# First block's convolution folded into TensorE products, and Mamba's states summed by an accumulating DMA

## What was changed

In the state-space block the convolution moves into the products. At the start VectorE multiplies the input weights by each of the four taps (`TAPS`). A token chunk of 128 then meets 512 channels in five products that accumulate in one PSUM bank: one for the bias, from three bfloat16 parts, and four whose token columns are shifted by 0 to 3. The result is already in token order, so the copies, the four passes of VectorE and the turns go; one SiLU takes it from PSUM. The two halves of the channels are scanned in `Y_ORDER`, mixed with the inputs of the other half.

In Mamba the identity products go. `YSUM` in SBUF starts as u*D; GpSimd issues one DMA per state that adds the 128x1024 product into it (512 KB), with two alternating source buffers. The banks so freed hold two broadcasts of B and C each. The taps lie in the expert weights' ring, whose first load therefore waits for the last such product. The lists in `RUNS`, the fixed order of the two streams, are new as well.

```diff
 (TensorE, state-space block)
-                        pe.matmul(bank(s, b % 2), win(b), XT[s][:, PAD:PAD + T], start=True, stop=True)\
-                            .then_inc(l0_u[s], 1)
...
-                        for c in range(NC):
-                            last = pe.transpose(bank4(s, 2 + j % 2)[:, c, :], CV[s][:, j % 2, c * P:(c + 1) * P], ident)
-                        last.then_inc(l0_xt[s], 1)
...
+                    out = bank(s, U_BANKS[i])
+                    pe.matmul(out, SM[:, 0:1].broadcast_to([96, P]), BPARTS[:, h * T:(h + 1) * T], start=True, stop=False)
+                    for t in range(4):
+                        last = pe.matmul(out, XT[s][:, c * P + t:c * P + t + P], TAPS[:, t, h * T:(h + 1) * T],
+                                         start=False, stop=(t == 3))
+                    last.then_inc(l0_u[s], 1)
 (VectorE, state-space block)
-                    conv(s, b % 2, lambda t: ("conv0_w", 4 * b + t), ("conv0_b", b)).then_inc(l0_cv[s], 1)
+                    dve.tensor_tensor(TAPS[:, :, cols], TAPS[:, :, cols],
+                                      w("l0_in", h * T, T).unsqueeze(1).broadcast_to([P, 4, T]), ALU.mult)\
+                        .then_inc(taps_ready, 1)
 (ScalarE, state-space block)
-                        act.activation(UP[s][:, b % 2, PAD:PAD + T], bank(s, b % 2), ACT.Copy).then_inc(l0_up[s], 1)
...
-                        act.activation(BIG2[s][:, :, (j % 4) * P:(j % 4 + 1) * P], bank4(s, 2 + j % 2), ACT.Copy)\
-                            .then_inc(l0_xc[s], 1)
...
-                        act.activation(CV[s][:, b % 2, :], CV[s][:, b % 2, :], ACT.Silu).then_inc(l0_sl[s], 1)
+                    act.activation(BIG2[s][:, c, :], bank(s, U_BANKS[i]), ACT.Silu).then_inc(l0_sl[s], 1)
 (TensorE, Mamba)
-                    for j in range(2):
-                        pe.matmul(bank(s, j), ident, BIG2[s][:, 2 + j, :], start=(n == 0), stop=(n == NM - 1))\
-                            .then_inc(m_ya[s], 1)
 (GpSimd, Mamba)
+            def add_state(s, n):
+                yield
+                pool.wait_ge(m_scan[s], m_scan.at(s, 4 * n + 3))
+                if n:
+                    pool.wait_ge(summed[s % NS], state_added(s, n - 1))
+                pool.dma_start(YSUM[s], YC[s][n % 2], accum_op=ALU.add).then_inc(summed[s % NS], 16)
...
                     pool.tensor_tensor(BIG2[s][:, 1, :], BIG1[s][:, 3, :], BSB[s], ALU.mult).then_inc(m_d1[s], 1)
+                    if n:
+                        yield from add_state(s, n - 1)
+                yield from add_state(s, NM - 1)
 (VectorE, Mamba)
-                    if n:
-                        dve.wait_ge(m_ya[s], m_ya.at(s, 2 * n - 1))
-                    dve.tensor_tensor(BIG2[s][:, 2:4, :], UP[s][:, :, PAD:PAD + T],
-                                      bank(s, 3).unsqueeze(1).broadcast_to([P, 2, T]), ALU.mult).then_inc(m_scan[s], 1)
+                    if n >= 2:
+                        dve.wait_ge(summed[s % NS], 16 * (s // NS * NM + n - 1))
+                    dve.tensor_tensor(YC[s][n % 2], UP[s][:, :, PAD:PAD + T],
+                                      bank(s, 2 + n % 2).unsqueeze(1).broadcast_to([P, 2, T]), ALU.mult)\
+                        .then_inc(m_scan[s], 1)
```

More of the change, by code:

```diff
@@ L99 @@
           "w11", "y1", "w12", "w13", "w14", "w15", "y2", "w16", "w17", "w18", "w19", "y3", "w20", "w21", "w22", "y4", "y5"]
+U_ORDER = ((0, 0), (0, 1), (0, 2), (0, 3), (1, 3), (1, 2), (1, 1), (1, 0))
+U_BANKS = (0, 1, 2, 3, 2, 0, 2, 3)
+Y_ORDER = ((0, 3), (0, 2), (0, 1), (0, 0), (1, 3), (1, 2), (1, 1), (1, 0))
+Y_BANKS = (0, 1, 3, 1, 0, 1, 2, 3)
 GROUPS_AT = {1: (2, 3), 5: (4,), 10: (5,)}
@@ L110 @@
     "pe": [
[10 rows of a table removed]
-    "act": [
[8 rows of a table removed]
-    "dve": [
[11 rows of a table removed]
[10 rows of a table added]
+    "act": [
[7 rows of a table added]
+    "dve": [
[9 rows of a table added]
     "pool": [
-        1, 2, 1, 1, 2, 1, 1, 1, 2, 2, 4, 1, 2, 1, 3, 1, 2, 1, 3, 1, 2, 2, 1, 1, 1, 8, 2, 2, 11, 1, 6, 1, 1,
-        2, 5, 1, 2, 1, 3, 1, 3, 1, 3, 1, 1, 28, 18, 17, 1, 1, 2, 1, 1, 2, 1, 1, 18, 19, 16, 16],
+        1, 1, 1, 1, 1, 1, 4, 1, 10, 1, 5, 1, 2, 1, 9, 1, 3, 1, 1, 1, 2, 4, 1, 2, 1, 14, 1, 8, 1, 1, 1, 1, 1,
+        1, 22, 1, 9, 1, 1, 1, 1, 1, 10, 1, 3, 2, 3, 46, 18, 17, 1, 1, 3, 3, 1, 1, 18, 19, 16, 16],
     "sp": [
-        1, 1, 32, 2, 3, 33, 34, 8, 1, 7, 1, 3, 1, 19],
+        1, 1, 33, 2, 2, 33, 34, 8, 1, 5, 1, 4, 1, 20],
 }
@@ L182, in expert_loads, with network @@
     return order
-def network(nc, x_d, w_d, p_d, c_d, sel_d, a_d, e1_d, e3_d, r8_d, xs_d, ys_d, out_d, layers=NLAYERS):
+def network(nc, x_d, w_d, p_d, c_d, sel_d, t_d, cb_d, a_d, e1_d, e3_d, r8_d, xs_d, ys_d, out_d, layers=NLAYERS):
     ctx = ExitStack()
@@ L209, in network @@
         KEY = [sb(f"key{s}", [P, NKEY]) for s in range(NS)] * ROUNDS
+        flat_ring = ring[:, :, :].rearrange("p k n -> p (k n)")
+        TAPS = flat_ring[:, 0:4 * DI].rearrange("p (t n) -> p t n", t=4)
+        BIAS = [flat_ring[0:96, 4 * DI + k * DI:5 * DI + k * DI] for k in range(2)]
+        BPARTS = flat_ring[0:96, 6 * DI:6 * DI + DI // 2].bitcast(BF16)
         XN = [KEY[s][:, 0:T].rearrange("p (c n) -> p c n", c=NC) for s in range(NB)]
+        YSUM = [KEY[s][:, T:3 * T].rearrange("p (j n) -> p j n", j=2) for s in range(NB)]
+        YC = [[BIG2[s][:, 2:4, :], MT[s][:, 0:2 * T].rearrange("p (j n) -> p j n", j=2)] for s in range(NB)]
+        BSB = [XT[s][:, PAD:PAD + T] for s in range(NB)]
         PARTS = sb("qkv_parts", [P, 2, 3, T], F32R)
@@ L281, in network, with G @@
         general_ended = sem("general_ended")
+        general_sems = []
+        def G(name, total):
+            sems = [sem(f"g_{name}_stream{s}") for s in range(NS)]
+            general_sems.extend(sems)
+            return Signal(sems, 0, total, lambda r: 0)
+        g_up, g_cv, g_xc = G("up", 8), G("cv", 8), G("xc", 8)
+        taps_in = sem("in_taps")
+        taps_ready = sem("taps_ready")
         stored = sem("stored")
@@ L291, in network @@
         ys_out = [[sem(f"ys_out{s}_{g}") for g in range(2)] for s in range(NS)]
+        summed = [sem(f"states_summed_stream{s}") for s in range(NS)]
         setup_pool = sem("setup_pool")
@@ L342, in network @@
         l0_u = S("pe", 8)
-        l0_xt = S("pe", 8)
         l0_y = S("pe", 8)
@@ L348, in network @@
         l0_zs = S("act", 8)
-        l0_up = S("act", 8)
         l0_sl = S("act", 8)
-        l0_xc = S("act", 8)
         l0_yn = S("act", 8)
@@ L354, in network @@
         l0_mt = S("dve", 4)
-        l0_cv = S("dve", 8)
         l0_yg = S("dve", 8)
@@ L378, in network @@
         m_bc = S("pe", 2 * NM)
-        m_ya = S("pe", 2 * NM)
         m_o = S("pe", 1)
@@ L387, in network @@
         m_cv = S("dve", 2)
-        m_mix = S("dve", 5)
+        m_mix = S("dve", 4)
         m_scan = S("dve", 4 * NM)
@@ L526, in first_block_general @@
                 eng.sem_clear(general_ended)
-                for x in (*stage_sems.values(), dve_own, act_own, g_dma, g_row, g_ps, g_sum):
+                for x in (*stage_sems.values(), *general_sems, dve_own, act_own, g_dma, g_row, g_ps, g_sum):
                     eng.sem_clear(x)
@@ L546, in _ @@
             sp.dma_start(W[:, cuts[0]:cuts[1]], w_d[:, cuts[0]:cuts[1]]).then_inc(wsem[0], 16)
+            sp.dma_start(flat_ring[:, 0:4 * DI], t_d).then_inc(taps_in, 16)
+            sp.dma_start(BIAS[0], cb_d).then_inc(taps_in, 16)
             sp.dma_start(R8[:], r8_d).then_inc(in_sem["r8"], 16)
@@ L571, in layer @@
                                 sp.wait_ge(g.eb[s], g.eb.at(s, 0))
+                            if q == 0:
+                                for i in range(NB):
+                                    sp.wait_ge(l0_u[i], l0_u.at(i, -1))
                             if q >= RING:
@@ L633, in state_space, with state_added @@
                 return layer
+            def state_added(s, n):
+                return 16 * (s // NS * NM + n + 1)
+            def add_state(s, n):
[4 more added lines that the diff above has]
+                pool.dma_start(YSUM[s], YC[s][n % 2], accum_op=ALU.add).then_inc(summed[s % NS], 16)
             def mamba(s):
@@ L644, in mamba @@
                         pool.wait_ge(m_scan[s], m_scan.at(s, 4 * n - 2))
-                    pool.tensor_tensor(BIG2[s][:, 1, :], BIG1[s][:, 3, :], MT[s][:, 0:T], ALU.mult).then_inc(m_d1[s], 1)
+                    pool.tensor_tensor(BIG2[s][:, 1, :], BIG1[s][:, 3, :], BSB[s], ALU.mult).then_inc(m_d1[s], 1)
+                    if n:
+                        yield from add_state(s, n - 1)
+                yield from add_state(s, NM - 1)
             def plain(layer):
@@ L738, in state_space, with gated_input @@
             def state_space(general):
-                def conv_block(s, b):
+                def gated_input(s, i):
+                    h, c = U_ORDER[i]
                     yield
[L741 to L744, removed]
```

(200 more changed lines are left out.)

## The program it belongs to

```python
# layer 0, per sequence: 512 tokens, 128 -> 1024 channels
xc = (x @ in_proj_w.T)[..., :1024]          # z, B and C are the other columns
y  = conv1d(xc over time, conv_w, 4 taps, depthwise, causal)
xh = silu(y + conv_b)
yssd = _ssd_scan(xh, B, C, A_param)         # as masked products over chunks of 128 tokens
yg = yssd * silu(z)
out = layernorm(yg) @ out_proj_w.T

# layer 2 (Mamba), after its own projection, convolution and softplus
dA  = exp(dt * A)                           # for each of 16 states n
dBu = (dt * u) * B_n
h_t = dA_t * h_(t-1) + dBu_t                # scan over time
y   = sum over n of h * C_n + u * D
out = (y * silu(z)) @ W_out
```

## Baseline

| | before |
|---|---|
| median of 3 runs, us (range) | 1456.59 (1453.21 to 1458.61) |
| profiled execution, us | 1457.64 |
| span of the profile, us | 1455.8 |
| TensorE matmul busy, us (share) | 1101.5 (76%) |
| VectorE busy, us (share) | 889.0 (61%) |
| ScalarE busy, us (share) | 620.3 (43%) |
| GpSimd busy, us (share) | 280.7 (19%) |

### One profiled run, no edit

How to read it: one execution, slowest core, us unless ns; L and a number is a source line. 1 busy time by engine, 2 the same in 40 slices (tenths; PEclk the granted TensorE clock), 3 DMA queues, 4 the chain that set the end, 5 groups by cost and what they waited for, 6 DMA issues and landing times.

```text
span 1455.8 us, 14697 instructions
## 1 busy us (share of the span) xinstructions
PE 1101.5 (76%) x4840; PEld 698.1 (48%) x4840; DVE 889.0 (61%) x1891; ACT 620.3 (43%) x1161; POOL 280.7 (19%) x257
## 2 busy tenths in 40 slices
PE   0988757677788577657873798989899899868591
PEld 0545512233354234424663674545555547757591
DVE  4587689987866788988850363734626524443342
ACT  1542376426624773255941443262443326323130
POOL 1200112322102112235216004000000040041204
PEclk9999876878997689858996799989999799888796
DMA  9000000000000000013554651000000026358582
GB/s 362 8 0 1 1 0 1 0 0 0 1 0 1 0 0 0 1 46 102 167 181 127 210 168 35 1 0 0 1 1 0 1 77 201 118 178 283 181 285 77
DMA packets 46466, 102.52 MB, mean 70 GB/s; under 512 B 4648, under 2 KB 30384, under 8 KB 45744
## 3 DMA queue, kind: packets, MB, share of 16 engines
q1 hardware_dynamic: 41712, 88.25, 18.7%
q0 software_dynamic: 4096, 8.40, 1.9%
q10 hardware_dynamic: 576, 4.87, 0.8%
HBM read 87.21 MB, written 14.29 MB: 70 GB/s over the span
## 4 chain that ended last, share of the span: by engine, by line
PE 42%; DVE 12%; ACT 8%; issue 7%; DMA 6%; another core or an unknown queue 4%; POOL 4%; SPq 1%; POOLq 0%; DVEq 0%; ACTq 0%
PE ps L1688 6%; PE ps L1792 5%; PE ps L1854 5%; DMA expert_ring<-in_e_dram 4%; PE ps L1523 3%; PE ps L1824 3%; PE ps L1575 3%; PE ps L1764 2%; DVE up L1279 2%; DVE big L1286 2%; PE ps L1812 2%; PE ps L1892 1%; PE ps L1705 1%; POOL slots_dram L664 1%
## 5 line engine op out<-in xcount | busy, mean ns | idle before, releaser
L1792 PE MATMUL ps<-big,expert_ring 128*128 128x128 f32 x1104 | 156.3, 294 | 60.6 <-DMA expert_ring<-in_e_dram 31.1
L1792 PEld LDWEIGHTS ps<-big,expert_ring 128*128 128x128 f32 x1104 | 143.5, 205 | 73.2 <-DMA expert_ring<-in_e_dram 36.4
L1279 DVE TENSOR_TENSOR_SCAN up<-cv,big 128x512 f32<-128x512 f32 x128 | 160.8, 1296 | 14.9 <-ACT cv L852 12.7
L608 POOL TENSOR_TENSOR rstd<-ve,nhalf 128x4 f32<-128x4 f32 (+1 forms) x40 | 44.9, 1124 | 639.8 <-DVE ve L1060 498.4
L1688 PE MATMUL ps<-big,consts 128*128 128x512 f32 x256 | 159.9, 759 | 0.0
L645 POOL TENSOR_TENSOR big<-big,mt 128x512 f32<-128x512 f32 x64 | 88.3, 1382 | 305.8 <-ACT mt L845 176.5
L1854 PE MATMUL ps<-big,weights 128*128 128x512 f32 x256 | 118.2, 606 | 5.9 <-DVE big L1448 5.2
L1705 PE MATMUL ps<-q,row_pick 96*128 96x512 bf16 x128 | 56.0, 454 | 86.9 <-DVE big L1286 69.5
L1764 PE MATMUL ps<-expert_ring,big 128*128 128x128 f32 x736 | 105.4, 290 | 8.5 <-ACT big L898 6.0
L1396 DVE SCALAR_TENSOR_TENSOR big<-ps,expert_ring,key 128x128 f32<-128x128 f32 x184 | 51.9, 345 | 91.2 <-PE ps L1792 45.9
L1764 PEld LDWEIGHTS ps<-expert_ring,big 128*128 128x128 f32 x736 | 96.7, 204 | 13.6 <-ACT big L898 9.3
(11 more groups left out here) (247 smaller groups left out, 1929.9 us busy)
## 6 DMA issues: line engine op xcount, KB each, us to landing
expert_ring<-in_e_dram SPq DMA_DIRECT2D x46, 836.0 KB
expert_ring<-in_e_dram SPq DMA_DIRECT2D x46, 578.0 KB
big<-slots_dram SPq DMA_DIRECT2D x20, 256.0 KB, 3.8
results_dram<-mt SPq DMA_DIRECT2D x20, 256.0 KB, 5.3
weights<-in_w_dram ACTq DMA_DIRECT2D x1, 3072.0 KB, 18.6
slots_dram<-big SPq DMA_DIRECT2D x2, 1024.0 KB, 18.3
weights<-in_w_dram SPq DMA_DIRECT2D x1, 1600.0 KB, 12.3
big<-in_sel_dram SPq DMA_DIRECT2D x1, 1024.0 KB, 6.6
```

Source lines behind the costliest of these rows:

```text
L1279: dve.tensor_tensor_scan(UP[s][:, j, PAD:PAD + T], CV[s][:, j, :], BIG2[s][:, j, :], 0.0, ALU.mult, ALU.add).then_inc(m_scan[s], 1)
L1792: last = pe.matmul(bank4(s, r if m else b % 2)[:, k, :], ring[:, q % RING, r * T + k * P:r * T + (k + 1) * P], XGT[s][:, b // 4 % 4, b % 4 ...
```

## On the chip

Run time went up by 1.1%.

The changed kernel takes 1474.72 us (median of 10 runs, 1464.37 to 1482.99), the kernel before 1458.58 us (10 runs, 1453.21 to 1463.03): a ratio of 1.0114, 95% interval 1.0086 to 1.0142. It is slower by about 16 us. The profiled execution took 1475.31 us.

A forecast was written before the change was run, and what follows sets the result against it. From 36 to 655 us no engine was held full throughout, but each in turn (VectorE 80%, TensorE 74% busy). From about 100 us by VectorE and 10 to 80 by TensorE it took 65: 1390 us, between 1335 and 1442.

The forecast's parts named there:

- what the work taken off VectorE was held to be worth: 36 to 655 us: 83 us less VectorE work shortens the stretch by about 100 us; 65 us taken.
- What the change takes off the engines: State-space block and Mamba: VectorE loses about 95 us and gets back about 12; TensorE loses about 5 to 60 net.
- The added tap products: State-space block on TensorE: 32 groups of eight records at 0.43 to 0.67 us each, 110 to 170 us.
- The step from busy time to the end: 36 to 655 us: at VectorE's 80% share about 100 us shorter, by TensorE's account 10 to 80.
- vanish under the other stream's Mamba: State-space blocks, heavier on TensorE: one stream's block can run under the other's Mamba if the new order staggers them.
- The sum by DMA: Mamba: stays hidden if one transfer lands in less than a step, some 8 us per stream.
- The rival in the prediction: Mamba: transfers of 10 us or more set the steps' pace, about 1500 us; chance of slower 0.14.
- Nothing behind 800 us changes: The program behind 800 us: no change in time expected there.

## Review

### Why the prediction was wrong

The main cause of the outcome: the states of the last Mamba are summed by 16 transfers of 512 KB that go one after the other, because each adds to the same tile. Beside the loads of the experts' weights one takes 5.8 us (median; up to 8.3), so a state took 6.45 us, where it took 5.42 in the kernel before and takes 5.2 with the transfers off its way. Of the 23 us by which this Mamba's first product with C came earlier than in the kernel before, 1 was left at its end. With a transfer of 64 KB in its place the kernel took 1449.8 us, with two sums in turn and the same bytes 1454.3 us, beside 1474.7 us. A second cause is the new order of the two streams behind that point: with the old one there, all else new, the kernel took 1460.4 us. With two sums and the old later order it took 1442.0 us, against 1460.5 us of the kernel before run beside it: rid of these two costs the change is a gain of 1.3%, with them it is a loss of 1.1%. They are 33 of the 85 us between the forecast and the measured time. The larger rest is what the work taken off VectorE was held to be worth: rid of both costs, the change is worth 18 us, and 65 were forecast.

- **What the change takes off the engines was right.** About 83 us were forecast off VectorE and 5 to 60 us off TensorE; the page shows 73 us (889.0 to 815.8) and 36 us (1101.5 to 1066.0). The added tap products were put at 110 to 170 us and measure 118.
- **The step from busy time to the end was wrong.** VectorE was 80% busy from 36 to 655 us, and 83 us less of its work was turned into 100 us less time, of which 65 were taken. That share is an average over stages with different limits. The block's chain through VectorE became TensorE's: from 36 to 182 us TensorE is 141 of 146 us busy and VectorE 60, where it had been 101. Sequence 1 leaves its block at 217 us and not at 164, and at the ends of the first two Mambas, one of each stream, only 4 and 3 us are won. With three of four tap products left out, 81 us less of TensorE, the kernel took 1423.3 us, 51 us less: 30 of these are there when sequence 1 leaves its block, with 40 us of products gone. The prediction let most of the added products vanish under the other stream's Mamba. For the first two blocks that was wrong; for the later two it was about right, as 41 us less of products brought some 9 us there. The last 12 of the 51 us came behind the last Mamba, and their cause is open. What the new order ahead of the last Mamba does apart from the products was not tested.
- **The sum by DMA was held to be hidden as long as a transfer lands within a step of some 8 us.** This is the step that turned the sign. Eight microseconds is about a step while both streams are in Mamba (6.4 and 11.9 us in the kernel before); the last Mamba shares VectorE with little else, took 5.42 us a state already in the kernel before, and takes 5.2 with the transfers off its way. A transfer takes 4.6 us in quiet, with half a microsecond to the next issue 5.1 us, and more beside other traffic. The rival in the prediction had this mechanism, but asked for 10 us or more and priced it at 1500 us; it set in once a link took longer than the 5.2 us of a step, and cost 20 to 25 us. In the first three Mambas, at 6.2 to 8.5 us a state, it cost next to nothing: with a transfer of 64 KB their pace was 6.0 to 8.5.
- **"Nothing behind 800 us changes" was wrong.** The computation there is the same, but the order lists are new for the whole program. Both traces end the last Mamba within a microsecond (742 and 741 us), and the changed one ends 18 us later. The old order from there on gave back 14 us. One place shows it: in the new order TensorE stands idle for 19 us before work of stream 1 that waits for scattered rows, in the old one for 11 to 12, and in those 36 us it does 8 to 9 us less work. The rest was not taken apart.

The clock went down too: the granted clock from 218 to 291 us fell from 0.76 to 0.61 as TensorE's busy time there fell from 51 to 30 us. VectorE is 69 of 73 us busy in both, so it sets the pace of that stretch, and the clock is no cause there.

The Trainium skill, DMA: Bandwidth & Descriptors, Anatomy of one DMA — SWDGE (gpsimd) path, gives a fit for one transfer issued by GpSimd, 2.0 us and the bytes at 436 GB/s; by it a plain 512 KB would be an estimated 3.2 us. The 64 KB transfer comes near it (an estimated 2.2 us by the fit, 2.4 measured); the accumulating 512 KB does not, at 4.6 us in quiet. The Trainium skill, DMA: Bandwidth & Descriptors, Rules for kernel authors, says that an accumulating DMA reads its destination and writes it later, and that one must wait for the earlier one's semaphore. That is the wait in this kernel's chain; no run here took it away on one tile, the two sums used two tiles.

### What to carry to other kernels

A chain of accumulating transfers on one tile has a floor of a transfer's full time from issue to landing for each link (here 4.6 us in quiet, and half a microsecond to the next issue); compare it with the fastest step that the loop ever has, where one stream runs alone beside the heaviest other traffic, and not with the mean step. Two tiles in turn covered most of the latency here: 20 us came back, where a transfer of an eighth gave 25. When work moves from one engine to another, read for each stage which engine is full there before and after, and price a new instruction order as a change of its own, even over code that stays the same.

### What the runs showed of the hardware that was not expected

- The accumulating transfer of 512 KB inside SBUF lands 4.6 us after its issue in quiet, one of 64 KB 2.4 us; the 448 KB between them take 2.2 us, an estimated 210 GB/s from these two. Beside the expert loads the median is 5.8 us and the longest 8.3 us.
- With two in flight the DMA share of the stretch from 640 to 710 us is 1.00 at 240 GB/s, and one transfer takes 6.7 us (median; up to 10.2). The Mamba is still not slowed (5.19 us a state, 5.15 with the 64 KB transfer), though the loads run beside it.
